# Choosing among equal maxima on GpSimd instead of VectorE, in a two-layer gated cross-attention kernel

## The chip, the cores and the metric

One of the eight cores of a Trainium2 chip runs the whole program. The metric is the time of one execution in device microseconds. TensorE multiplies matrices, VectorE and ScalarE work on what it leaves in the PSUM banks, GpSimd sees SBUF alone, and SyncE issues DMAs. Each engine takes its instructions in the order in which they stand in its own program; semaphores tie the engines together.

## The reference

For eight batches of 128 rows and 512 columns, two layers run one after the other, each of an attention and a feed-forward part with a gate and a residual. The part that matters here is the feed-forward of the first layer:

```python
inter = xf @ c1_w.T @ c2_w.T                      # xf: 128 x 512, inter: 128 x 1792
blk = inter.reshape(B * T, 56, 32)                # 56 blocks of 32
idx = jnp.argmax(blk, axis=-1) + arange(0, 1792, 32)
h = relu(einsum('bkm,bm->bk', w1[idx], xf))       # one hidden unit per block
out = einsum('bk,bkm->bm', h, w2t[idx])
```

argmax takes the first of equal maxima. The kernel forms all 1792 hidden units and multiplies them with a mask that is nonzero at the first maximum of each block. Around it stand an attention by FFT with the nine best delays per channel (layer 0), a softmax attention and a gathered feed-forward (layer 1).

## The kernel before, in words

A pipeline of ten steps t = 0 to 9 works on three batches at once: part a (first attention) on batch t, part b (the feed-forward with the mask) on batch t - 1, part c (second attention) on batch t - 2. The last feed-forward follows in two groups behind gathers, its first group inside the last step. Each engine has its own function step, in which the order of the work is written out by hand; nothing is scheduled by a planner. Steps 2 to 7 hold all three parts and are alike.

The feed-forward of part b goes over four chunks q of the 1792 units, three of 512 and one of 256. On TensorE, gate_2(q) writes inter into bank 5 and hidden(q) the hidden units into bank 6. On VectorE, mask(q) makes the mask in five instructions, each behind the one before: bmax (the block's maximum), eq (is it equal to the maximum), key (eq times a table desc that falls from 32 to 1), kmax (the block's largest key) and eq again (is the key equal to kmax). masked_hidden(q) rectifies bank 6 and multiplies it with the mask into h. TensorE transposes h into bank 4 (hidden_T(q)), ScalarE copies that to hT_hi, VectorE takes the rest as hT_lo (hidden_low(q)), and ffn_out(q) multiplies both with w2. hidden(q + 1) waits for masked_hidden(q), and gate_2(q + 1) for the first eq of chunk q.

Between these, VectorE does keys_low (kv_s, part c), corr_products (part a: the products, from which TensorE makes the correlations; ScalarE copies them to SBUF), top_nine (maximum, nmx, replacing, maximum, replacing), softmax_shift(k) (maxima nsmax for ScalarE's exponentials of group k) and top_weights (four products with a sum, a reciprocal, four scalings), whose result TensorE transposes in weights_T. TensorE's order from the start of hidden(0) on is: hidden(0), gate_2(1), query coefficients, queries, values, hidden_T(0), correlations, hidden(1), scores(0), gate_2(2), scores(1), ffn_out(0), hidden(2), probs_T(0), weights_T, probs_T(1), hidden_T(1), gate_2(3), scores(2) and (3), ffn_out(1) and so on.

GpSimd takes inverse roots for the four normalisations of a step (a sum, then a power with -0.5, both of one column). In steps 0 and 1 it also subtracts: the weights come in 17 pieces through three buffers, ScalarE rounds a piece (hi) and GpSimd takes the rest (lo). SyncE loads piece n when piece n - 3 is done:

```python
sp.wait_ge(*s_lo.upto(n - 3))
sp.dma_start(raw_piece(n), all_pieces[n][2]).then_inc(s_raw[n % 3].sem, 16)
```

TensorE waits for the pieces that it needs: in step 1 ffn_out(0) for pieces 6 and 7, hidden(2) for 8 and 9, ffn_out(1) for 10 and 11, hidden(3) for 12, ffn_out(2) for 13 and 14, ffn_out(3) for 15.

## Time and profile before

| | |
|---|---|
| median of 3 runs | 470.94 us (469.12 to 471.27) |
| profiled execution | 468.71 us, span of its instructions 466.3 us |
| TensorE busy | 406.7 us, 87% of the span |
| VectorE busy | 336.1 us, 72%, 840 instructions |
| ScalarE busy | 226.6 us, 49% |
| GpSimd busy | 81.4 us, 17%, 102 instructions |
| mean granted TensorE clock | 0.96 of full speed |

Busy time is the sum over the span; an engine can be busy and still not be what the others wait for. In the profile TensorE is PE, VectorE DVE, ScalarE ACT, GpSimd POOL. Matmul ends are modelled, so neighbouring rows of PE overlap. A row of a timeline gives the start from the span's beginning, the time, the line, the operation with its tiles, and in brackets the idle time ahead of it with what ended it.

### The profile page before, as it was taken

Reading aid. Unit: us, or ns where it says so; the run is one execution under the profiler, and the core shown is the slowest. Engines: PE = TensorE matmul, PEld = TensorE weight load, DVE = VectorE, ACT = ScalarE, POOL = GpSimd, SP = SyncE. Lnnn points to the kernel's source line nnn. Section 1 sums busy time; section 2 is a strip of 40 time slices with the busy share of each in tenths; the row PEclk is TensorE's granted clock in tenths of the full one; section 3 lists DMA queues with packets and bytes.
Section 4 is the critical chain, followed back from the end, with each engine's and each line's share of the span. In section 5 each row is a group of like instructions: output and inputs, shape, how many; then the busy total and the mean of one; then the engine's idle time right before and its main releaser. Section 6 shows DMA issues by size and latency. Waiting matters only on the chain.

```text
span 466.3 us, 7062 instructions
## 1 busy us (share of the span) xinstructions
PE 406.7 (87%) x2424; PEld 293.7 (63%) x2424; DVE 336.1 (72%) x840; ACT 226.6 (49%) x618; POOL 81.4 (17%) x102
## 2 busy tenths in 40 slices
PE   4165969899999999999999999999999899696985
PEld 2133746677667766676667666866776677573763
DVE  3744997689778977897789778977997765632531
ACT  5522423455355525462646163717371445596852
POOL 1935069100020002000200020011001300100153
PEclk9668988999999999999999999999999999898998
DMA  8641146000110111010101010201011531100251
GB/s 293 194 138 45 46 135 174 4 1 14 56 45 1 27 44 45 2 42 27 45 1 59 11 45 2 67 2 46 0 25 62 187 158 46 46 1 1 79 167 70
DMA packets 19106, 28.62 MB, mean 61 GB/s; under 512 B 1664, under 2 KB 10880, under 8 KB 19072
## 3 DMA queue, kind: packets, MB, share of 16 engines
q1 hardware_dynamic: 8496, 16.98, 11.6%
q0 software_dynamic: 1552, 6.42, 4.0%
q10 hardware_dynamic: 9024, 4.79, 3.3%
q8 instruction: 19, 0.31, 0.3%
q14 instruction: 15, 0.12, 0.1%
HBM read 22.02 MB, written 6.29 MB: 61 GB/s over the span
## 4 chain that ended last, share of the span: by engine, by line
PE 72%; DVE 9%; ACT 9%; issue 5%; POOL 1%; ACTq 0%; DVEq 0%; POOLq 0%
PE bank L839 17%; PE bank L819 12%; PE bank L738 10%; PE bank L876 6%; PE bank L786 5%; PE bank L914 5%; PE bank L781 3%; PE bank L768 3%; PE bank L754 3%; PE bank L866 2%; PE bank L889 2%; DVE work L1110 2%; ACT work L488 2%; ACT work L490 2%; PE bank L922 1%
## 5 line engine op out<-in xcount | busy, mean ns | idle before, releaser
L412 POOL TENSOR_TENSOR vare<-mv,eps 128x1 f32<-128x1 f32 x32 | 6.5, 202 | 334.9 <-DVE mv L1068 334.9
L559 ACT ACTIVATE probs_all<-bank,nsmax 128x128 f32<-128x128 f32 x128 | 45.1, 378 | 35.4 <-DVE nsmax L1191 35.4
L524 ACT ACTIVATE hT_hi<-bank 128x512 fp32r<-128x512 f32 (+1 forms) x32 | 17.3, 541 | 84.2 <-PE bank L738 84.2
L839 PE MATMUL bank<-w_hi,hT_hi 128*128 128x512 f32 x112 | 41.4, 487 | 1.3 <-ACT hT_hi L524 1.1
L426 POOL TENSOR_TENSOR w_lo<-probs_all,w_hi 128x1024 fp32r<-128x1024 f32 x14 | 33.7, 2410 | 21.2 <-ACT w_hi L605 20.5
L819 PE MATMUL bank<-w_hi,x1T_hi 128*128 128x512 f32 (+1 forms) x128 | 33.8, 385 | 0.3 <-DVE x1T_lo L1232 0.3
L876 PE MATMUL bank<-ckv,qT 128*128 128x512 f32 x64 | 32.6, 609 | 0.1
L839 PE MATMUL bank<-w_hi,hT_lo 128*128 128x512 f32 x112 | 31.5, 398 | 1.3 <-DVE hT_lo L1239 1.3
L738 PE MATMUL bank<-ident,probs_all 128*128 128x128 f32 x192 | 29.4, 277 | 3.6 <-ACT probs_all L559 3.6
L1191 DVE TENSOR_REDUCE nsmax<-bank 128x4 f32<-128x512 f32 x32 | 21.5, 688 | 15.0 <-PE bank L876 14.8
L839 PE MATMUL bank<-w_lo,hT_hi 128*128 128x512 f32 x112 | 31.7, 400 | 0.0
L819 PE MATMUL bank<-w_hi,x1T_lo 128*128 128x512 f32 (+1 forms) x128 | 31.0, 364 | 0.0
L819 PE MATMUL bank<-w_lo,x1T_hi 128*128 128x512 f32 (+1 forms) x128 | 30.9, 363 | 0.0
L839 PEld LDWEIGHTS bank<-w_hi,hT_hi 128*128 128x128 f32 x112 | 20.8, 193 | 15.8 <-issue 11.6
L786 PE MATMUL bank<-work,inv 128*128 128x512 f32 x64 | 29.3, 600 | 0.0
L738 PEld LDWEIGHTS bank<-ident,probs_all 128*128 128x128 f32 x192 | 23.1, 142 | 8.7 <-ACT probs_all L559 5.1
L1123 DVE TENSOR_TENSOR work<-bank,work 128x512 f32<-128x512 f32 x32 | 20.0, 684 | 10.9 <-PE bank L781 10.9
L559 ACT ACTIVATION_READ_ACCUMULATOR probs_all<-bank,nsmax 128x1 f32 x128 | 27.7, 216 | 0.0
L738 PE MATMUL bank<-ident,ffn 128*128 128x128 f32 x144 | 23.1, 280 | 3.7 <-DVE ffn L1072 3.5
L839 PEld LDWEIGHTS bank<-w_hi,hT_lo 128*128 128x128 f32 x112 | 21.5, 193 | 6.5 <-DVE hT_lo L1239 1.7
L1239 DVE TENSOR_TENSOR hT_lo<-bank,hT_hi 128x512 fp32r<-128x512 f32 (+1 forms) x32 | 19.8, 619 | 7.9 <-ACT hT_hi L524 6.9
L819 PEld LDWEIGHTS bank<-w_hi,x1T_hi 128*128 128x128 f32 x128 | 21.1, 188 | 6.6 <-issue 3.3
(142 smaller groups left out, 951.7 us busy)
## 6 DMA issues: line engine op xcount, KB each, us to landing
probs_all<-in_w SPq DMA_DIRECT2D x14, 512.0 KB, 3.7
scratch<-probs_all ACTq DMA_DIRECT2D x16, 256.0 KB, 2.3
ctx_in<-in_ctx SPq DMA_DIRECT2D x8, 256.0 KB, 3.2
x_and_x<-in_x SPq DMA_DIRECT2D x8, 256.0 KB, 3.7
qT<-in_ctx_t SPq DMA_DIRECT2D x8, 256.0 KB, 2.7
probs_all<-in_c2r SPq DMA_DIRECT2D x2, 448.0 KB, 8.1
inv<-in_inv SPq DMA_DIRECT2D x1, 384.0 KB, 6.7
fwd<-in_fwd ACTq DMA_DIRECT2D x1, 256.0 KB, 3.4
```

Of the source, the lines that this page charges most:

```text
L426: i = pool.tensor_tensor(lo, raw, hi.bitcast(F32), ALU.subtract)
L524: act.activation(hT_hi[:, 0:n], bank[4][:, 0:n], ACT.Copy).then_inc(b_hT.sem, 1)
L559: e = act.activation(pr[:, k % 2, r, :], bank[2 + k % 2][:, r * P:(r + 1) * P], ACT.Exp, bias=nsmax[:, k, r:r + 1], accum_out=sums[:, k, r ...
L738: m = pe.transpose(dst[:, k * P:(k + 1) * P], src[:, k * P:(k + 1) * P], ident[:])
L786: m = pe.matmul(bank[1][:], inv[:, 2 + j, :], xo[:, j, :], start=j == 0, stop=j == 3)
L819: m = pe.matmul(bank[6][:, 0:n], x[:, k, :], w[:, k, k0:k0 + n], start=j == 0, stop=j == len(passes) - 1)
L839: m = pe.matmul(bank[7][:], x[:, k * P:(k + 1) * P], w[:, k0 // P + k, :], start=q == 0 and j == 0, stop=q == nq - 1 and j == len(passes) - 1)
L876: pe.matmul(bank[2 + k % 2][:], qT[:, k, :], ckv[:].rearrange("p r t -> p (r t)"), start=True, stop=True)\
L914: m = pe.matmul(up_bank(v, pair)[:, r * UT:(r + 1) * UT], w[:, g, 2 * pair + r, :], x[:, v, :], start=j == 0, stop=j == len(passes) - 1)
L1123: m = dve.tensor_tensor(xo[:, 2 * j + k, :], bank[1 - j][:], kf[:, 2 * j + k, :], ALU.mult)
L1191: dve.tensor_reduce(nsmax[:, k, :], bank[2 + k % 2][:].rearrange("p (r t) -> p r t", t=P), AX, ALU.max, negate=True).then_inc(c_max.sem, 1)
L1239: dve.tensor_tensor(hT_lo[:, 0:n], bank[4][:, 0:n], hT_hi[:, 0:n].bitcast(F32), ALU.subtract)\
```

## The change

The choice among equal maxima moves. VectorE's mask(q) keeps bmax and the first eq. A new function of GpSimd, first_of_equals(q), does the rest in eight instructions, each behind the one before: eq times a table whose entries are powers of four, falling within the block; five halvings that add the upper half of each block to the lower until one sum is left; half of that sum (kmax); and kmax minus the weighted eq. The result is negative at the first maximum alone. The table is made once, in step 1, by a power of 4.0 with 32 columns; its load shrinks from 512 to 32 columns.

eq gets two buffers by the parity of q, which lets mask(q + 1) write while the mask of q is still made or in use. masked_hidden(q) now multiplies bank 6 with (mask < 0) and rectifies no longer. ScalarE's copy of the transposed h becomes a Relu, and hidden_low takes the maximum with 0 ahead of its subtraction.

On VectorE, masked_hidden(0) moves behind corr_products and mask(1), and mask(2) moves ahead of softmax_shift(0) and top_weights, right behind masked_hidden(1). On GpSimd the four calls of a step stand between the first root and the second; in step 1 the splits of the remaining pieces stand between the four calls. TensorE's and ScalarE's order stays.

```diff
-        desc = sb("desc", [P, CH], BF16)
+        desc = sb("desc", [P, BLK], BF16)
...
-        eq = sb("eq", [P, CH], BF16)
+        eq = sb("eq", [P, 2, CH], BF16)
...
 # gpsimd, step
-                if fill == 1:
-                    split(*range(7, NPIECES))
+                if b:
+                    for q, ends in enumerate((10, 12, 15, NPIECES)):
+                        first_of_equals(q, t - 1)
+                        if fill == 1:
+                            split(*range((7, 10, 12, 15)[q], ends))
...
+            def first_of_equals(q, s):
+                n = CHUNKS[q][1]
+                nb = n // BLK
+                if q == 0 and s == 0:
+                    pool.memset(key[:, 0:BLK], 4.0).then_inc(s_wt.sem, 1)
+                    pool.wait_ge(s_desc.sem, 16)
+                    pool.wait_ge(s_wt.sem, 1)
+                    pool.tensor_tensor(desc[:], key[:, 0:BLK], desc[:], ALU.pow).then_inc(s_wt.sem, 1)
+                    pool.wait_ge(s_wt.sem, 2)
+                pool.wait_ge(*b_eq.upto(s, q + 1))
+                pool.wait_ge(*b_sel.upto(s, q))
+                pool.tensor_tensor(blocks(key[:, 0:n]), blocks(eq[:, q % 2, 0:n]),
+                                   desc[:].unsqueeze(1).to_broadcast([P, nb, BLK]), ALU.mult).then_inc(b_key.sem, 1)
+                pool.wait_ge(*b_key.upto(s, q + 1))
+                of, at = blocks(key[:, 0:n]), 0
+                for level, width in enumerate((16, 8, 4, 2, 1)):
+                    to = eq[:, q % 2, at:at + nb * width].rearrange("p (b k) -> p b k", k=width)
+                    pool.tensor_tensor(to, of[:, :, 0:width], of[:, :, width:2 * width], ALU.add).then_inc(b_half.sem, 1)
+                    pool.wait_ge(*b_half.upto(s, 5 * q + level + 1))
+                    of, at = to, at + nb * width
+                pool.tensor_scalar(kmax[:, 0:nb], of[:, :, 0], 0.5, None, ALU.mult).then_inc(b_kmax.sem, 1)
+                pool.wait_ge(*b_kmax.upto(s, q + 1))
+                pool.tensor_tensor(blocks(eq[:, q % 2, 0:n]), wide(kmax, nb), blocks(key[:, 0:n]), ALU.subtract)\
+                    .then_inc(b_sel.sem, 1)
...
 # scalar, hidden_T
-                act.activation(hT_hi[:, 0:n], bank[4][:, 0:n], ACT.Copy).then_inc(b_hT.sem, 1)
+                act.activation(hT_hi[:, 0:n], bank[4][:, 0:n], ACT.Relu).then_inc(b_hT.sem, 1)
...
 # vector, mask
-                dve.tensor_tensor(blocks(eq[:, 0:n]), blocks(bank[5][:, 0:n]), wide(bmax), ALU.is_equal)\
+                dve.tensor_tensor(blocks(eq[:, q % 2, 0:n]), blocks(bank[5][:, 0:n]), wide(bmax, nb), ALU.is_equal)\
                     .then_inc(b_eq.sem, 1)
-                dve.wait_ge(*b_eq.upto(s, q + 1))
-                dve.tensor_tensor(key[:, 0:n], eq[:, 0:n], desc[:, 0:n], ALU.mult).then_inc(b_key.sem, 1)
-                dve.wait_ge(*b_key.upto(s, q + 1))
-                dve.tensor_reduce(kmax[:, 0:nb], blocks(key[:, 0:n]), AX, ALU.max).then_inc(b_kmax.sem, 1)
-                dve.wait_ge(*b_kmax.upto(s, q + 1))
-                dve.tensor_tensor(blocks(eq[:, 0:n]), blocks(key[:, 0:n]), wide(kmax), ALU.is_equal)\
-                    .then_inc(b_sel.sem, 1)
...
 # vector, masked_hidden
-                dve.scalar_tensor_tensor(out=h[:, 0:n], in0=bank[6][:, 0:n], scalar=0.0, in1=eq[:, 0:n],
-                                         op0=ALU.max, op1=ALU.mult).then_inc(b_h.sem, 1)
+                dve.scalar_tensor_tensor(out=h[:, 0:n], in0=eq[:, q % 2, 0:n], scalar=0.0, in1=bank[6][:, 0:n],
+                                         op0=ALU.is_lt, op1=ALU.mult).then_inc(b_h.sem, 1)
...
 # vector, hidden_low
-                dve.tensor_tensor(hT_lo[:, 0:n], bank[4][:, 0:n], hT_hi[:, 0:n].bitcast(F32), ALU.subtract)\
+                dve.scalar_tensor_tensor(out=hT_lo[:, 0:n], in0=bank[4][:, 0:n], scalar=0.0,
+                                         in1=hT_hi[:, 0:n].bitcast(F32), op0=ALU.max, op1=ALU.subtract)\
                     .then_inc(b_hTl.sem, 1)
```

VectorE's order before, in a steady step from mask(0) on. kv_s is keys_low, ffn<-bank,eq masked_hidden(0), work<-bank,work corr_products, and the last two rows begin mask(1):

```order
L1152 TENSOR_REDUCE bmax<-bank 128x16
L1154 TENSOR_TENSOR eq<-bank,bmax 128x512
L1157 TENSOR_TENSOR key<-eq,desc 128x512
L1159 TENSOR_REDUCE kmax<-key 128x16
L1161 TENSOR_TENSOR eq<-key,kmax 128x512
L1184 TENSOR_TENSOR kv_s<-bank,kv_s 32x128 x2
L1169 SCALAR_TENSOR_TENSOR ffn<-bank,eq 128x512
L1079 TENSOR_TENSOR work<-bank,work 128x512 x2
L1152 TENSOR_REDUCE bmax<-bank 128x16
L1154 TENSOR_TENSOR eq<-bank,bmax 128x512
```

The same stretch of VectorE after, up to the start of top_nine (MAX); ffn<-eq,bank is masked_hidden(0):

```order
L1188 TENSOR_REDUCE bmax<-bank 128x16
L1190 TENSOR_TENSOR eq<-bank,bmax 128x512
L1213 TENSOR_TENSOR kv_s<-bank,kv_s 32x128 x2
L1119 TENSOR_TENSOR work<-bank,work 128x512 x2
L1188 TENSOR_REDUCE bmax<-bank 128x16
L1190 TENSOR_TENSOR eq<-bank,bmax 128x512
L1198 SCALAR_TENSOR_TENSOR ffn<-eq,bank 128x512
L1126 MAX mx<-work 128x8 x4
```

masked_hidden(0) has moved from ahead of corr_products to behind the first two instructions of mask(1).

VectorE's order before, in the same step from hidden_low(0) (hT_lo) to mask(2); nsmax is softmax_shift, L1110 to L1117 are top_weights:

```order
L1239 TENSOR_TENSOR hT_lo<-bank,hT_hi 128x512
L1169 SCALAR_TENSOR_TENSOR ffn<-bank,eq 128x512
L1191 TENSOR_REDUCE nsmax<-bank 128x4 x2
L1110 SCALAR_TENSOR_TENSOR work,z<-work 128x128 x4
L1114 RECIPROCAL rz<-z 128x4
L1117 TENSOR_SCALAR work<-work,rz 128x128 x4
L1152 TENSOR_REDUCE bmax<-bank 128x16
L1154 TENSOR_TENSOR eq<-bank,bmax 128x512
```

The same stretch of VectorE after:

```order
L1268 SCALAR_TENSOR_TENSOR hT_lo<-bank,hT_hi 128x512
L1198 SCALAR_TENSOR_TENSOR ffn<-eq,bank 128x512
L1188 TENSOR_REDUCE bmax<-bank 128x16
L1190 TENSOR_TENSOR eq<-bank,bmax 128x512
L1220 TENSOR_REDUCE nsmax<-bank 128x4 x2
L1150 SCALAR_TENSOR_TENSOR work,z<-work 128x128 x4
L1154 RECIPROCAL rz<-z 128x4
L1157 TENSOR_SCALAR work<-work,rz 128x128 x4
```

The two instructions of mask(2) have moved from behind top_weights to ahead of softmax_shift(0).

GpSimd's order after, in step 1 from the table (desc<-key,desc) to mask 1; w_lo are pieces 7 to 9, key<-eq,desc begins a first_of_equals, the L478 rows are halvings:

```order
L467 TENSOR_TENSOR desc<-key,desc 128x32
L471 TENSOR_TENSOR key<-eq,desc 128x512
L478 TENSOR_TENSOR eq<-key 128x256
L478 TENSOR_TENSOR eq<-eq 128x128
L478 TENSOR_TENSOR eq<-eq 128x64
L478 TENSOR_TENSOR eq<-eq 128x32
L478 TENSOR_TENSOR eq<-eq 128x16
L481 TENSOR_SCALAR kmax<-eq 128x16
L483 TENSOR_TENSOR eq<-kmax,key 128x512
L434 TENSOR_TENSOR w_lo<-probs_all,w_hi 128x1024
L434 TENSOR_TENSOR w_lo<-probs_all,w_hi 128x2x512 x2
L471 TENSOR_TENSOR key<-eq,desc 128x512
```

Before, the ten subtractions of pieces 7 to 16 followed each other with nothing between; now mask 0 stands ahead of piece 7 and mask 1 behind piece 9.

## Rows read from the trace of the kernel before

**Rows 1.** The page's part 4: the chain that ended last, shares by engine.

```profile
PE 72%; DVE 9%; ACT 9%; issue 5%; POOL 1%; ACTq 0%; DVEq 0%; POOLq 0%
```

**Rows 2.** Stretches: one steady step (window, its us; busy us of each engine, PEclk, DMA).

```profile
229.40:275.50 46.10, 44.58 (x264) 32.72 (x264) 38.38 (x100) 22.56 (x69) 3.25 (x9) 1.00 0.10 29
```

**Rows 3.** Waits in a steady step, 222 to 268 (us total, times, longest).

```profile
POOL vare L412 <- DVE mv L1068: 42.5, 3, 37.8
DVE kv_s L1184 <- ACT cq L541: 1.1, 1, 1.1
```

**Rows 4.** TensorE's timeline, same step (start us, us, line, operation).

```profile
236.66 0.60 PE L738 MATMUL bank<-ident,ffn 128*128 128x128 f32 x4
249.82 0.60 PE L738 MATMUL bank<-ident,work 128*128 128x128 f32 x4
```

**Rows 5.** VectorE's timeline, same step.

```profile
230.99 0.69 DVE L1154 TENSOR_TENSOR eq<-bank,bmax 128x512 bf16<-128x512 f32 x1
...
235.35 0.69 DVE L1169 SCALAR_TENSOR_TENSOR ffn<-bank,eq 128x512 f32<-128x512 f32 x1
...
237.87 0.69 DVE L1154 TENSOR_TENSOR eq<-bank,bmax 128x512 bf16<-128x512 f32 x1
...
240.38 0.87 DVE L1086 MAX8 mx<-work 128x8 f32<-128x128 f32 x4
241.29 0.17 DVE L1089 TENSOR_SCALAR nmx<-mx 128x4 f32<-128x4 f32 x1
...
244.70 0.68 DVE L1239 TENSOR_TENSOR hT_lo<-bank,hT_hi 128x512 fp32r<-128x512 f32 x1
...
245.89 1.28 DVE L1191 TENSOR_REDUCE nsmax<-bank 128x4 f32<-128x512 f32 x2
...
248.26 0.88 DVE L1117 TENSOR_SCALAR work<-work,rz 128x128 f32<-128x128 f32 x4
```

**Rows 6.** GpSimd: one group by form (busy, mean ns), two timeline rows.

```profile
L426 POOL TENSOR_TENSOR w_lo<-probs_all,w_hi 128x1024 fp32r<-128x1024 f32 x14 | 33.7, 2410 | 21.2 <-ACT w_hi L605 20.5
...
226.26 0.19 POOL L412 TENSOR_TENSOR vare<-mv,eps 128x1 f32<-128x1 f32 x1 [3.23 <-DVE mv L1068]
226.53 0.55 POOL L414 TENSOR_TENSOR rstd<-vare,neg_half 128x1 f32<-128x1 f32 x1
```

**Rows 7.** Timeline of the fill: GpSimd's splits, VectorE's nmx and product.

```profile
15.01 0.35 DVE L1089 TENSOR_SCALAR nmx<-mx 128x4 f32<-128x4 f32 x1
...
58.13 7.57 POOL L426 TENSOR_TENSOR w_lo<-probs_all,w_hi 128x1024 fp32r<-128x1024 f32 x3 [12.45 <-ACT w_hi L605]
...
60.58 0.28 DVE L1110 SCALAR_TENSOR_TENSOR work<-work 128x128 f32<-128x128 f32 x1
60.79 2.50 DVE L1110 SCALAR_TENSOR_TENSOR work<-work 128x128 f32<-128x128 f32 x1
```

**Rows 8.** Timeline of step t = 1: VectorE, TensorE.

```profile
46.98 0.69 DVE L1154 TENSOR_TENSOR eq<-bank,bmax 128x512 bf16<-128x512 f32 x1
...
60.71 1.07 PE L819 MATMUL bank<-w_hi,x1T_hi 128*128 128x512 f32 x4
66.42 0.84 PE L738 MATMUL bank<-ident,work 128*128 128x128 f32 x4 [2.80 <-DVE work L1117]
```

**Rows 9.** Timeline of step t = 8: VectorE's eq(0), TensorE's hidden_T(0).

```profile
368.30 0.69 DVE L1154 TENSOR_TENSOR eq<-bank,bmax 128x512 bf16<-128x512 f32 x1
...
372.86 0.60 PE L738 MATMUL bank<-ident,ffn 128*128 128x128 f32 x4
```

**Rows 10.** Stretch with a low clock, and two ffn_out of the chain (start, us).

```profile
67.00:67.50 0.50, 0.50 (x5) 0.50 (x4) 0.50 (x1) 0.00 (x0) 0.00 (x0) 0.50 0.78 115
...
68.89 5.17 PE bank L839 x12
81.06 2.75 PE bank L839 x12
```

**Rows 11.** ScalarE's timeline, steady step: the copy of the correlations.

```profile
239.38 0.60 ACT L495 ACTIVATE work<-bank 128x512 f32<-128x512 f32 x1 [0.99 <-PE bank L768]
```

More of the change, by code:

```diff
@@ L196, in build @@
         s_desc = sig("s_desc")
+        s_wt = sig("s_wt")
         s_x = sig("s_x", 16)
@@ L239, in build @@
         b_key = sig("b_key", nq)
+        b_half = sig("b_half", 5 * nq)
         b_kmax = sig("b_kmax", nq)
@@ L290, in build, with blocks, wide @@
         s_out = sig("s_out")
+        def blocks(ap):
+            return ap.rearrange("p (b k) -> p b k", k=BLK)
+        def wide(ap, nb):
+            return ap[:, 0:nb].unsqueeze(2).to_broadcast([P, nb, BLK])
         places = [work[:].rearrange("p n d -> p (n d)"), x_and_x1[:].rearrange("p n d -> p (n d)")]
@@ L405, in _ @@
         def _(pool):
-            pool.dma_start(desc[:], desc_in).then_inc(s_desc.sem, 16)
+            pool.dma_start(desc[:], desc_in[:, 0:BLK]).then_inc(s_desc.sem, 16)
             pool.wait_ge(s_const, 2)
@@ L1146, in mask @@
                 nb = n // BLK
-                blocks = lambda ap: ap.rearrange("p (b k) -> p b k", k=BLK)
-                wide = lambda ap: ap[:, 0:nb].unsqueeze(2).to_broadcast([P, nb, BLK])
-                if q == 0 and s == 0:
-                    dve.wait_ge(s_desc.sem, 16)
                 dve.wait_ge(*b_int.upto(s, q + 1))
@@ L1284, in step @@
                     head_residual(0)
-                if b:
-                    masked_hidden(0, sb_)
                 if a:
@@ L1290, in step @@
                     mask(1, sb_)
+                    masked_hidden(0, sb_)
                 if a:
@@ L1295, in step @@
                     masked_hidden(1, sb_)
+                    mask(2, sb_)
                 if c:
@@ L1302, in step @@
                     head_inputs(5)
-                if b:
-                    mask(2, sb_)
                 if c:
```

## The prediction, made before the result was known

> **What bounds the kernel now.** I read the chain that ended last first: TensorE carries 72% of it [rows 1], so time is won or lost where TensorE waits. The stretches by step come next: six of the ten steps (t = 2 to 7) repeat with a period of 46.1 us, in which TensorE is busy 44.58 us at a granted clock of 1.00 [rows 2]. So a steady step holds 1.5 us of TensorE idleness, and any wait that I add to it is paid six times. The waits of one step show VectorE itself held up by ScalarE before keys_low (1.1 us), and GpSimd idle 37.8 us in a row [rows 3]. The two timelines of the step then give the places where VectorE is only just in time: masked_hidden(0) starts at 235.35 and hidden_T(0), which needs it, follows on TensorE at 236.66 [rows 4, 5]; top_weights ends at 249.1 and the transposes of its result start at 249.82 [rows 4, 5].
>
> **What is taken away.** Three VectorE instructions per chunk. From eq(1) at 237.87 to the MAX at 240.38 are 2.51 us [rows 5]; without the 0.72 of eq itself the three take 1.8 us, over four chunks some 6.7 us of a step. None of it stands on TensorE's chain by itself. In chunk 0 it becomes idleness, as keys_low behind it waits for ScalarE [rows 3].
>
> **What GpSimd takes over.** The trace has no bf16 operation and no halving on GpSimd, so I bound them by its nearest rows. A two-input operation of 128x1024 takes 2.41 us and one of 128x1 0.19 us [rows 6]: 0.19 plus 2.17 ns a column. The eight instructions of a 512 chunk then take 1.30, five halvings of 0.75, 0.47, 0.33, 0.26 and 0.22, 0.22, and 1.30, together 4.85 us; each waits for the one before, with 0.08 us from end to start as between the two root operations [rows 6], so 5.4 us, plus 0.1 at each end. The 256 chunk is 3.8 us. A step asks 20 us of GpSimd, and 37.8 are free [rows 3], so the roots are not delayed. Lower bound: no cost per column, eight times 0.19 and the hops, 2.1 us; upper bound: half as dear again, 8.0 us, for the 3-D patterns. I take 5.4, as two-input rows of the same engine are near.
>
> **Steady step, first stall.** eq(0) ends at 231.68 [rows 5], so sel(0) is there at 237.2. But VectorE comes later: masked_hidden(0), at 235.35 before, used to stand ahead of corr_products and mask(1), of which eq(1) started 2.52 behind it, at 237.87 [rows 5]. Now it stands behind these, so they move up by its 0.61 (eq(1) to 237.26) and it takes the last place, 237.87, ending 238.55. hidden_T(0) moves from 236.66 to 238.6: **+1.9 us**, set by VectorE's order alone, as long as the chain on GpSimd stays below 6.1 us.
>
> First the row, then a rule that speaks against this change. The three instructions cost VectorE 1.8 us [rows 5], and their stand-in 5.4 by GpSimd's rows, three times as much. The Trainium skill, page "GPSIMD Engine Reference", section 3, calls VectorE roughly twice as fast for ordinary elementwise work; twice would be 3.6 us, an estimate. Here that changes nothing, since both lie under 6.1; only the loss of step t = 8 below would shrink from 2.4 to 0.6, and the sum from 42 to 40.
>
> **Steady step, second stall.** The correlations and their copy go along by 1.9: the copy ended at 239.98 [rows 11] and now ends at 241.9, so top_nine starts at 241.95 instead of 240.38. Inside it the nmx operation now meets GpSimd at work, and the fill shows what that costs: nmx took 0.35 us [rows 7] instead of 0.17 [rows 5], and a product of top_weights, two inputs in SBUF, took 2.50 us instead of 0.28 while GpSimd worked on its 2.5 us instructions [rows 7]. VectorE stood still until GpSimd's instruction ended. In the new step the final subtract of mask 1 runs from 242.1 to 243.4 and nmx comes at 242.86: 0.5 us. top_nine ends at 246.8 (4.32 of its own, 240.38 to 244.70 [rows 5]). hidden_low(0) and masked_hidden(1) take 1.2 as before; then stand the two operations of mask(2), 1.3 us, that used to come behind top_weights. softmax_shift(0) starts at 249.3 (before 245.89), and top_weights, which ended 3.25 behind that start [rows 5], would end at 252.55. GpSimd is in mask 2 by then (from 249.5), and four products and four scalings each have operands in SBUF. The fill's pattern is one wait per GpSimd instruction with two VectorE instructions between [rows 7]: the rest of the product (0.25) and halvings of 0.75 and about 0.3, so 1.2 us, to 253.8. TensorE, delayed by 1.9, would be ready at 251.76, so the weights' transposes go from 249.82 to 253.85: **+4.0 us in all for the step**. Nothing later brings it back, since TensorE is continuous from there on. Bounds: +2.3 with no blocking at all, +5.6 if top_weights waits for the end of mask 2 (255.4). Six steps: 24 us, 14 to 34.
>
> **Step t = 8** has no correlations to wait for: eq(0) ends at 368.99, sel(0) comes at 374.5 and hidden_T(0) at 375.25 instead of 372.86 [rows 9]: 2.4 us, from 0 (a chain of 2.1 is hidden) to 5.
>
> **Step t = 1** also splits weights on GpSimd, which did pieces 9 to 11 from 58.13 on [rows 7], with 7 and 8 far ahead. Now mask 0 comes before piece 7 and mask 1 behind piece 9. eq(0) ends at 47.67 [rows 8], sel(0) comes at 53.2, masked_hidden(0) ends at 53.9; correlations and copy 3.4 behind (as 236.66 to 239.98 above), 57.3; nmx and the four exponentials 2.4; ScalarE's copy of piece 9 1.05; its split 2.4, ending at 63.2; and only then mask 1, 5.4. masked_hidden(1) ends at 69.4, and hidden(2), at 60.71 before [rows 8], starts at 69.5: +8.8. Behind it mask(2) 1.3 and top_weights 2.05, blocked some 3.3 by the splits of pieces 10 and 11 and by mask 2's product: 76.1 against 66.42 [rows 8], +9.7. The split of piece 15 and of wv stands ahead of the second root, about 1 more: **+10.5**, from 8 to 16. The upper end is the power table: 32 columns of pow, of which one costs 0.55 against 0.19 for an addition [rows 6]; 0.6 us at the least, 32 times 0.36 or 11.7 at the most. Up to 6.6 hides before eq(0); I take it as hidden, 5 more if not.
>
> **Edits at nothing.** ScalarE's Relu for Copy and hidden_low's maximum are on the same tiles and engines, with one PSUM operand as before; the instruction order shows no further table load. The mask with the is_lt is the same form as before. The smaller table load ends before t = 1. If they cost 0.1 us each, ScalarE's and VectorE's idleness in the second half of the step covers it.
>
> **The clock.** After TensorE had been idle 2.80 us [rows 8] its granted clock stood at 0.50, the lower of its levels, and one ffn_out took 5.17 us instead of 2.75 [rows 10]; with the 0.7 us gaps of the steady steps it stayed at 1.00 [rows 2]. My stalls of 1.9 and 1.6 us lie between. I charge two thirds of one fall of 2.4 us in half of the steps with stalls: 5 us, from 0 to 34 (a fall at each of 14 stalls).
>
> **Sum.** 24 + 2.4 + 10.5 + 5 = 42 us on the profiled execution of 468.71 us: 510.7. That execution lies 2.2 us below the median of the runs, 470.94, so the forecast for the median is **513 us**, some 9% slower.
>
> **Rivals.** *GpSimd's chain is the bound* (8.0 us, the upper end): sel(0) at 239.8 costs 2.0 more per steady step, the longer blocking 0.7, t = 8 2.6 and t = 1 5: 24 more, 537. For it: unknown patterns; against: rows of the same engine are linear. Chance 0.14. *Order only*: no blocking by the short instructions and no fall of the clock: 14 + 2.4 + 10.5 = 27, 498. For it: most of the instructions are short; against: [rows 7]. Chance 0.14. *Faster*: VectorE's relief shortens TensorE's own waits on VectorE, 1.5 us a step [rows 2], in seven steps 10 us, 460. It decides the case if hidden_T(0) still starts by 236.7, for which masked_hidden(0) would have to start by 236.1; against it two instructions of corr_products and two of mask(1) stand ahead, and keys_low waits for ScalarE anyway [rows 3]. Chance 0.04. *No change* (TensorE absorbs the stalls in idleness that its modelled ends hide): 471, chance 0.03. *Worse than all*: a fall at every stall and a long table, 42 + 29 + 5, 547; chance 0.04. The forecast's own case, about 500 to 525, has 0.61.
>
> **Numbers.** The range leaves out the outer edges of both slow rivals: 492 to 538. Within 0.5% is about what a measurement of this kernel can't tell from no change; slower 0.93, same 0.03, faster 0.04.
>
> **What would show it.** In the steady step: TensorE waiting for ffn from VectorE before hidden_T(0), about 1.8 us, and for work ahead of the weights' transposes, about 1.6; masked_hidden(0) held by VectorE's order, not by eq from GpSimd; top_weights' products longer than 0.29 us; a period near 50 us; in t = 1 a gap of about 6 us before hidden(2). I am wrong if the period stays near 46, if GpSimd's eight take much less or more than 5.4, or if the first wait is named GpSimd.

## The result, and the profile after

The changed kernel takes **506.31 us** (median of 4 runs, 505.54 to 507.40) against 471.11 us (469.12 to 471.86) for the kernel before on the same chip: a ratio of **1.078 [1.075, 1.080]**. The forecast was 513 us, from 492 to 538. The profiled execution has a span of 503.8 us. The first two lines are the page's busy times and its chain that ended last:

```profile
PE 415.4 (82%) x2424; PEld 299.3 (59%) x2424; DVE 285.9 (57%) x744; ACT 225.7 (45%) x618; POOL 215.4 (43%) x360
...
PE 52%; DVE 21%; ACT 10%; issue 7%; POOL 7%; DMA 1%; ACTq 0%; POOLq 0%; DVEq 0%
```

VectorE is busy for 50 us less than before and GpSimd for 134 us more. Yet VectorE's share of the chain has risen from 9% to 21% [rows 1]: less work, but more of it stands where TensorE waits.

Stretches of the new kernel follow, cut where TensorE starts gate_1 of a step. A row has the window, its us, the busy us of TensorE, of its weight loads (PEld), of VectorE, ScalarE and GpSimd, the granted clock, and the DMAs' share and GB/s. They are step 1, step 4, step 5, and from step 8 to the end.

```profile
43.54:101.09 57.55, 41.01 (x159) 28.85 (x158) 29.37 (x75) 16.62 (x27) 43.52 (x47) 0.85 0.27 81
...
198.64:248.93 50.29, 46.38 (x265) 34.28 (x264) 32.53 (x87) 22.42 (x69) 19.38 (x41) 0.97 0.08 27
248.93:297.71 48.78, 44.74 (x265) 32.64 (x264) 32.56 (x87) 22.41 (x69) 19.39 (x41) 1.00 0.08 28
...
396.44:503.80 107.36, 84.57 (x646) 63.01 (x646) 41.34 (x84) 57.71 (x159) 34.65 (x55) 0.94 0.22 76
```

The same cuts of the kernel before, step 1 and from step 8 on (its steady step is in [rows 2]):

```profile
43.17:88.22 45.05, 37.82 (x160) 27.20 (x158) 37.20 (x84) 16.62 (x27) 21.63 (x13) 0.92 0.35 104
...
364.84:466.30 101.46, 83.19 (x646) 61.93 (x646) 47.80 (x96) 57.79 (x159) 18.78 (x23) 0.95 0.24 81
```

So step 1 costs 12.5 us more and the end from step 8 on 5.9. Steps 2 to 7 run from 101.09 to 396.44, 295.35 us against 276.62 before (88.22 to 364.84): 18.7 more. The start costs 0.4. Together these are the 37.5 us between the spans.

**Steady step.** TensorE in step 5, which answers to [rows 4]:

```profile
260.65 0.66 PE L778 MATMUL bank<-ident,ffn 128*128 128x128 f32 x4 [1.78 <-DVE ffn L1198]
...
274.52 0.66 PE L778 MATMUL bank<-ident,work 128*128 128x128 f32 x4 [0.78 <-DVE work L1157]
```

Both waits are the ones forecast, and both are for VectorE: 1.78 us ahead of hidden_T(0), 0.78 ahead of weights_T. VectorE in the same step (to [rows 5]), then GpSimd with mask 0, the end of mask 1 and one halving of mask 2:

```profile
259.31 0.69 DVE L1190 TENSOR_TENSOR eq<-bank,bmax 128x512 bf16<-128x512 f32 x1
259.92 0.68 DVE L1198 SCALAR_TENSOR_TENSOR ffn<-eq,bank 128x512 f32<-128x512 bf16 x1
...
264.67 0.28 DVE L1129 TENSOR_SCALAR nmx<-mx 128x4 f32<-128x4 f32 x1
...
271.91 0.28 DVE L1150 SCALAR_TENSOR_TENSOR work<-work 128x128 f32<-128x128 f32 x1
...
272.12 0.29 DVE L1150 SCALAR_TENSOR_TENSOR work<-work 128x128 f32<-128x128 f32 x1
...
272.33 0.76 DVE L1150 SCALAR_TENSOR_TENSOR work<-work 128x128 f32<-128x128 f32 x1
...
273.55 0.91 DVE L1157 TENSOR_SCALAR work<-work,rz 128x128 f32<-128x128 f32 x4
```

```profile
253.81 1.17 POOL L471 TENSOR_TENSOR key<-eq,desc 128x512 bf16<-128x512 bf16 x1 [2.31 <-DVE eq L1190]
255.06 0.67 POOL L478 TENSOR_TENSOR eq<-key 128x256 bf16<-128x256 bf16 x1
...
257.64 1.04 POOL L483 TENSOR_TENSOR eq<-kmax,key 128x512 bf16<-128x512 bf16 x1
...
263.88 1.04 POOL L483 TENSOR_TENSOR eq<-kmax,key 128x512 bf16<-128x512 bf16 x1
...
272.12 0.82 POOL L478 TENSOR_TENSOR eq<-key 128x256 bf16<-128x256 bf16 x1
```

GpSimd ends mask 0 at 258.68, 4.87 us after it began. masked_hidden(0) starts at 259.92, directly behind eq(1) on VectorE, with no idle time ahead of it: it waits for its turn, not for GpSimd. Later the third product of top_weights takes 0.76 us instead of 0.28 while GpSimd does the first halving of mask 2, and that halving takes 0.82 instead of 0.67.

In steps 4 and 6 the clock falls besides. In step 4:

```profile
210.36 1.05 PE L778 MATMUL bank<-ident,ffn 128*128 128x128 f32 x4 [1.78 <-DVE ffn L1198]
```

This is hidden_T(0), and it takes 1.05 us instead of 0.66: from 210.5 to 212.0 the granted clock is 0.50, the lower of the two levels.

**Step 1.** GpSimd from the table to mask 1 and its last split, then VectorE, then TensorE (to [rows 7, 8]):

```profile
41.51 5.43 POOL L467 TENSOR_TENSOR desc<-key,desc 128x32 bf16<-128x32 bf16 x1
...
52.99 4.77 POOL L434 TENSOR_TENSOR w_lo<-probs_all,w_hi 128x1024 fp32r<-128x1024 f32 x2
61.86 2.38 POOL L434 TENSOR_TENSOR w_lo<-probs_all,w_hi 128x1024 fp32r<-128x1024 f32 x1 [4.09 <-ACT w_hi L645]
64.31 1.15 POOL L471 TENSOR_TENSOR key<-eq,desc 128x512 bf16<-128x512 bf16 x1
...
92.58 1.28 POOL L432 TENSOR_TENSOR wv_s<-probs_all,wv_s 64x512 fp32r<-64x512 f32 x1
```

```profile
69.18 0.69 DVE L1198 SCALAR_TENSOR_TENSOR ffn<-eq,bank 128x512 f32<-128x512 bf16 x1 [5.81 <-POOL eq L483]
...
71.76 2.45 DVE L1150 SCALAR_TENSOR_TENSOR work<-work 128x128 f32<-128x128 f32 x1
...
94.88 0.55 DVE L1112 TENSOR_SCALAR ffn<-x_and_x,mv,rstd 128x512 f32<-128x512 f32 x1 [2.64 <-POOL rstd L422]
```

```profile
69.97 2.04 PE L859 MATMUL bank<-w_hi,x1T_hi 128*128 128x512 f32 x4 [5.36 <-issue]
...
76.57 0.66 PE L778 MATMUL bank<-ident,work 128*128 128x128 f32 x4 [1.76 <-DVE work L1157]
...
95.81 1.22 PE L879 MATMUL bank<-w_hi,hT_lo 128*128 128x512 f32 x2 [2.06 <-DVE hT_lo L1268]
...
97.68 3.62 PE L794 MATMUL bank<-ctx_in,fwd 128*128 128x512 f32 x4
```

GpSimd idles for 4.09 us before the split of piece 9 and only then begins mask 1. masked_hidden(1) waits 5.81 us for it, and hidden(2) behind it starts after 5.36 us of idleness. Its first pass then takes 2.04 us instead of the 1.07 of [rows 8]: the granted clock is 0.50 from 69.9 to 73. At the end the splits of piece 15 and of wv (90.14 to 93.86) hold up the second root, VectorE's normalisation waits 2.64 us for that, and hidden_low(3), which TensorE needs, stands behind it. Behind its wait of 2.06 us TensorE goes at a clock of 0.50 to the end of the step: the last row takes 3.62 us, where it took 1.88 before.

**Step 8.** GpSimd, VectorE and TensorE (to [rows 9]):

```profile
402.49 0.94 POOL L490 DMA_INDIRECT work<-scratch,idx  x1 [0.30 <-issue]
...
403.44 1.17 POOL L471 TENSOR_TENSOR key<-eq,desc 128x512 bf16<-128x512 bf16 x1
```

```profile
408.34 0.69 DVE L1198 SCALAR_TENSOR_TENSOR ffn<-eq,bank 128x512 f32<-128x512 bf16 x1 [3.60 <-POOL eq L483]
```

```profile
409.08 1.11 PE L778 MATMUL bank<-ident,ffn 128*128 128x128 f32 x4 [4.67 <-DVE ffn L1198]
409.85 2.05 PE L859 MATMUL bank<-w_hi,x1T_hi 128*128 128x512 f32 x4
```

The pass of hidden(1) in the last row, in the kernel before:

```profile
373.22 1.18 PE L819 MATMUL bank<-w_hi,x1T_hi 128*128 128x512 f32 x4
```

eq(0) was ready at 400.58, but GpSimd was issuing the four DMAs of gather(0) until 403.43. Mask 0 began behind them. After the wait of 4.67 us the granted clock is 0.50 from 409 to 411, and hidden(1)'s first pass takes 2.05 us instead of 1.18.

### The profile page after: what moved, and what is told of

It reads as the page before. It is cut to its first block, busy times and chain, and to the rows that moved or that the text cites. A ratio compares the mean times of both kernels' runs of the same rounds, so it can differ in the third digit from the quotient of the medians.

```text
span 503.8 us, 7253 instructions
## 1 busy us (share of the span) xinstructions
PE 415.4 (82%) x2424; PEld 299.3 (59%) x2424; DVE 285.9 (57%) x744; ACT 225.7 (45%) x618; POOL 215.4 (43%) x360
## 4 chain that ended last, share of the span: by engine, by line
PE 52%; DVE 21%; ACT 10%; issue 7%; POOL 7%; DMA 1%; ACTq 0%; POOLq 0%; DVEq 0%
PE bank L879 11%; PE bank L778 10%; PE bank L954 4%; PE bank L826 4%; PE bank L808 4%; PE bank L916 4%; PE bank L859 3%; PE bank L794 3%; DVE work L1150 3%; PE bank L821 3%; POOL w_lo L434 2%; DVE ffn L1198 2%; DVE work L1157 2%; DVE work L1119 2%; DVE nsmax L1220 2%
## 5 line engine op out<-in xcount | busy, mean ns | idle before, releaser
L471 POOL TENSOR_TENSOR key<-eq,desc 128x512 bf16<-128x512 bf16 (+1 forms) x32 | 33.3, 1042 | 100.7 <-DVE eq L1190 99.0
L778 PE MATMUL bank<-ident,ffn 128*128 128x128 f32 x144 | 25.3, 299 | 22.2 <-DVE ffn L1198 18.7
L478 POOL TENSOR_TENSOR eq<-eq 128x16 bf16<-128x16 bf16 (+4 forms) x128 | 37.2, 290 | 10.0
L859 PE MATMUL bank<-w_hi,x1T_hi 128*128 128x512 f32 (+1 forms) x128 | 35.6, 402 | 5.7 <-issue 5.4
L778 PEld LDWEIGHTS bank<-ident,ffn 128*128 128x128 f32 x144 | 18.5, 152 | 27.5 <-DVE ffn L1198 21.7
L483 POOL TENSOR_TENSOR eq<-kmax,key 128x512 bf16<-128x512 bf16 (+1 forms) x32 | 29.9, 935 | 2.7
L859 PEld LDWEIGHTS bank<-w_hi,x1T_hi 128*128 128x128 f32 x128 | 22.1, 197 | 12.5 <-issue 9.6
```

The costliest lines, as they stand in the source:

```text
L471: pool.tensor_tensor(blocks(key[:, 0:n]), blocks(eq[:, q % 2, 0:n]), desc[:].unsqueeze(1).to_broadcast([P, nb, BLK]), ALU.mult).then_inc(b ...
L478: pool.tensor_tensor(to, of[:, :, 0:width], of[:, :, width:2 * width], ALU.add).then_inc(b_half.sem, 1)
L483: pool.tensor_tensor(blocks(eq[:, q % 2, 0:n]), wide(kmax, nb), blocks(key[:, 0:n]), ALU.subtract)\
L778: m = pe.transpose(dst[:, k * P:(k + 1) * P], src[:, k * P:(k + 1) * P], ident[:])
L859: m = pe.matmul(bank[6][:, 0:n], x[:, k, :], w[:, k, k0:k0 + n], start=j == 0, stop=j == len(passes) - 1)
```

## The experiments

Theory: the steady step loses to VectorE's order, and to products that wait for GpSimd; step 1 to splits that stand ahead of a mask; step 8 to the gather ahead of the mask. Rivals: the length of GpSimd's chain is the bound everywhere; VectorE is slowed wherever GpSimd works; freed time goes to falls of the clock. The kernel before had medians of 469.4 to 469.8 us on the chips of these runs. So ratios are compared, with 1.078 for the change.

### mask(2) back behind top_weights

```diff
                     masked_hidden(1, sb_)
-                    mask(2, sb_)
...
                 if d:
                     head_inputs(5)
+                if b:
+                    mask(2, sb_)
```

> Only the place of mask(2) on VectorE changes: it goes back behind top_weights. Theory (VectorE's order and two products that wait for GpSimd make the second stall): softmax_shift(0) starts 1.3 us earlier in the step, top_weights runs while GpSimd is idle (its third product 0.29 us again instead of 0.76), and the 0.78 us that TensorE waits for the weights in each of the six steady steps go; with a similar part of step 1 the time falls from 506.3 by about 5 us, to 501. Mask 2 is then made later, by about 274.1 to 279.0 in the step that began at 248.93, against masked_hidden(2) at 279.1 now: if that does not fit, up to 0.4 us of each step come back. Rival (VectorE is slowed by GpSimd's work wherever the two meet): the loss moves to the instructions that mask 2 meets next, and the time stays at 506.

Measured: 500.7 us, ratio 1.067 [1.064, 1.070]. A steady step, weights_T in it, and a row from TensorE's last step:

```profile
245.44:293.22 47.78, 44.51 (x265) 32.67 (x264) 32.14 (x87) 22.52 (x69) 18.99 (x41) 1.00 0.09 28
```

```profile
270.09 0.60 PE L778 MATMUL bank<-ident,work 128*128 128x128 f32 x4
...
464.06 0.42 PE L954 MATMUL bank<-w_hi,w_lo 128*128 128x256 f32 x1
```

The wait for the weights is gone and the step is 1.00 us shorter. None of steps 2 to 7 has a lowered clock any more, as steps 4 and 6 had (50.29 and 50.23 us, clock 0.97), though the wait of 1.78 us ahead of hidden_T(0) is still in each of them. But in the last part rows of 0.28 us now take 0.42, at a clock of 0.50 from 463 to 466, and the stretch from step 8 on is 110.2 us instead of 107.4; step 1 grew by 1.3. So the total met the expected 501 by gains and losses that were not expected.

### masked_hidden(0) ahead of mask(1)

```diff
-                    mask(1, sb_)
                     masked_hidden(0, sb_)
+                    mask(1, sb_)
```

> Only masked_hidden(0) moves on VectorE, to between corr_products and mask(1). Theory (the first stall is VectorE's order): GpSimd's mask 0 ends at 258.68 and corr_products at 258.6 in the step that began at 248.93, so hidden_T(0) starts at 259.4 instead of 260.65; the wait ahead of it falls from 1.78 to about 0.6 us, six steps give 7 us, and step 1 nothing, as there GpSimd ends last: 499 to 500. Rival (the length of GpSimd's chain is what the first stall waits for): hidden_T(0) stays where it is, 506; the wait would be named GpSimd.

Measured: 497.93 us, ratio 1.061 [1.058, 1.065]. VectorE and TensorE in a steady step:

```profile
252.14 0.69 DVE L1198 SCALAR_TENSOR_TENSOR ffn<-eq,bank 128x512 f32<-128x512 bf16 x1
```

```profile
252.88 0.66 PE L778 MATMUL bank<-ident,ffn 128*128 128x128 f32 x4 [0.59 <-DVE ffn L1198]
```

The wait fell from 1.78 to 0.59 us, as expected, and the step to 47.46. The first stall was VectorE's order. The 0.59 that remain are the end of mask 0 and of corr_products, which nearly coincide. Here too steps 2 to 7 have no fall of the clock, and the stretch from step 8 on grew to 110.3 us.

### Step 1: mask 1 ahead of the split of piece 9

```diff
-                    for q, ends in enumerate((10, 12, 15, NPIECES)):
+                    for q, ends in enumerate((9, 12, 15, NPIECES)):
...
-                            split(*range((7, 10, 12, 15)[q], ends))
+                            split(*range((7, 9, 12, 15)[q], ends))
```

> Only step 1 changes on GpSimd: mask 1 is made ahead of the split of piece 9 instead of behind it. Theory (in step 1 hidden(2) waits for mask 1, which stands behind a split that waits for ScalarE): mask 1 runs at about 57.9 to 62.7 instead of 64.3 to 69.2, the split of piece 9 at 62.8 to 65.2, and hidden(2), which needs both, starts at 65.3 instead of 69.97; of these 4.7 us, 4 to 5 are seen at the end, 501 to 502. Rival (step 1 is bounded by GpSimd's sum of work, ten splits and four masks, in whatever order): mask 2 and the splits behind it end as late as before, less than 1 us is gained, 505 to 506.

Measured: 504.22 us, ratio 1.073 [1.070, 1.077]. Step 1, and hidden(2) in it:

```profile
43.27:95.23 51.96, 40.19 (x159) 29.37 (x158) 29.65 (x72) 16.62 (x27) 43.06 (x46) 0.87 0.30 90
```

```profile
65.35 1.08 PE L859 MATMUL bank<-w_hi,x1T_hi 128*128 128x512 f32 x4
```

hidden(2) starts at 65.35 without a wait, and the step gives 5.6 us. Of these only about 2 arrive. Steps 3, 5 and 7 are now 1.4 to 1.5 us longer than in the changed kernel (50.14, 50.20 and 49.96 us), steps 4 and 6 as much shorter, and the stretch from step 8 on 2.9 longer, though nothing was edited there: one fall of the clock more in the steady steps (0.97 in steps 3, 5 and 7) and a lower clock at the end (0.91 instead of 0.94). The mechanism stands; the expected total does not.

### Step 8: the gather behind the masks

```diff
-            pipeline(step, first_part)
+            pipeline(step)
...
 # gpsimd, step, behind the four masks
+                if t == NB:
+                    first_part()
```

> Only step 8 changes on GpSimd: the four DMAs of gather(0), which stand ahead of mask 0, are issued behind mask 3. Theory (mask 0 waits for GpSimd's issue of the gather): mask 0 starts at 400.7 instead of 403.44, hidden_T(0) at 406.3 instead of 409.08, and the time falls by 2 to 3 us, to 503.5 to 504. Rival (the last feed-forward, which needs the gathered rows, is what ends last): the gather comes some 25 us later and the gain is lost, 506 or more.

Measured: 504.0 us, ratio 1.073 [1.070, 1.076]. hidden_T(0) in step 8, which began at 397.06:

```profile
406.93 0.66 PE L780 MATMUL bank<-ident,ffn 128*128 128x128 f32 x4 [1.89 <-DVE ffn L1200]
```

That is 9.87 us into the step instead of 12.64 (409.08 less 396.44): 2.8 us back. After this shorter wait hidden(1)'s first pass takes 1.17 us again, without a fall of the clock. The gain arrives: the stretch from step 8 on is 104.04 us instead of 107.36. Before the change hidden_T(0) came at 8.02.

### The four moves together

> The four moves of the earlier runs together (mask(2) behind top_weights, masked_hidden(0) ahead of mask(1), mask 1 ahead of the split of piece 9 in step 1, gather(0) behind the masks in step 8); all work stays where the change put it. Theory (the loss is a matter of order): the steady step falls from 48.78 us by the 1.32 and the 1.00 that the two moves gave alone, to 46.5; step 1 from 57.55 to about 52; the stretch from step 8 on by 2 to 3; no fall of the clock in the steady steps: 478 to 481, that is 2% above the kernel before instead of 7.5%. Rival (the parts do not add, since a stall that goes makes room for another, or for a fall of the clock elsewhere, as the run with the move in step 1 showed): 488 or more.

Measured: 487.23 us, ratio 1.038 [1.035, 1.042]. The steady step is 46.56 us as expected, with a clock of 1.00, but step 1 is 55.55 instead of 52, and the total misses the expected 478 to 481. VectorE's last product and GpSimd's start of mask 2 there:

```profile
67.94 2.43 DVE L1152 SCALAR_TENSOR_TENSOR work<-work 128x128 f32<-128x128 f32 x1
```

```profile
72.96 1.15 POOL L473 TENSOR_TENSOR key<-eq,desc 128x512 bf16<-128x512 bf16 x1 [2.73 <-issue]
```

In step 1 top_weights stands still for two splits, in two products of 2.49 and 2.43 us. With mask(2) behind it GpSimd gets its input late, idles for 2.73 us, and its later splits are late in turn. So the move of mask(2) conflicts there with the splits; alone it had made step 1 1.3 us longer.

### Without the halvings

```diff
                 for level, width in enumerate((16, 8, 4, 2, 1)):
                     to = eq[:, q % 2, at:at + nb * width].rearrange("p (b k) -> p b k", k=width)
-                    pool.tensor_tensor(to, of[:, :, 0:width], of[:, :, width:2 * width], ALU.add).then_inc(b_half.sem, 1)
-                    pool.wait_ge(*b_half.upto(s, 5 * q + level + 1))
-                    of, at = to, at + nb * width
+                    pass
```

> The five halvings are left out, so that the mask is no longer nonzero at the first maximum of a block; all else is as after the change. GpSimd's eight instructions become three, 2.6 us instead of 4.87. Theory (VectorE's order sets the steady step, GpSimd's masks set steps 1 and 8): hidden_T(0) still waits 1.78 us in a steady step, for masked_hidden(0) that starts directly behind mask(1), and the step stays within 0.5 us of 48.78; step 1 falls by 4 to 6 us and step 8 by 2: 497 to 500. Rival (the length of GpSimd's chain is the bound of every step): the steady step falls by 2 us as well, 486.

Measured: 499.13 us, ratio 1.064 [1.060, 1.068]. GpSimd's last instruction of mask 0 and TensorE in a steady step:

```profile
248.03 1.04 POOL L481 TENSOR_TENSOR eq<-kmax,key 128x512 bf16<-128x512 bf16 x1
```

```profile
253.26 0.66 PE L776 MATMUL bank<-ident,ffn 128*128 128x128 f32 x4 [1.78 <-DVE ffn L1196]
```

GpSimd is done 4.2 us before hidden_T(0) starts, and TensorE waits the same 1.78 us; the steady step is 48.60, 0.18 less. Step 1 falls by 7.0 us, to 50.58 (4 to 6 were expected), step 8 and what follows by 1.0 (2 were expected). So the rival of the chain's length falls for the steady step and holds for step 1.

### GpSimd waits for top_weights before mask 2

```diff
+                        if q == 2 and a and fill is None:
+                            pool.wait_ge(*a_w.upto(t))
```

> One wait is added on GpSimd, in steps 2 to 7: mask 2 does not begin before top_weights has ended. Theory (products of top_weights wait for GpSimd's instructions): the third product takes 0.28 us again instead of 0.76, the wait ahead of the weights' transposes falls from 0.78 to about 0.3 us, the steady step by 0.5 to 48.3; mask 2 ends at 279.4 instead of 276.1 in the step that began at 248.93, 0.3 late for VectorE, which TensorE does not feel before 280.9: 503 to 504, less if a fall of the clock goes with it. Rival (the 0.76 has another cause, such as the read of the accumulator): it stays, and nothing is gained, 506.

Measured: 504.04 us, ratio 1.073 [1.070, 1.077]. The product and TensorE:

```profile
269.91 0.28 DVE L1152 SCALAR_TENSOR_TENSOR work<-work 128x128 f32<-128x128 f32 x1
```

```profile
271.59 0.66 PE L780 MATMUL bank<-ident,work 128*128 128x128 f32 x4 [0.26 <-DVE work L1159]
```

With VectorE's order unchanged the product takes 0.28 us again, the wait falls from 0.78 to 0.26, the step to 48.25. That is the price of meeting GpSimd: 0.5 us a step. One fall of the clock is left in steps 2 to 7: it stands in step 7 (49.44 us, 0.97), where hidden_T(0) takes 1.11 us behind its wait of 1.79.

### Chunk 0 on VectorE, chunks 1 to 3 on GpSimd

```diff
+        def on_gpsimd(q, s):
+            return q > 0 and s > 0
...
 # vector, mask: behind the first eq
+                if on_gpsimd(q, s):
+                    return
 # then key, kmax and eq, as before the change
...
 # vector, step
+                    masked_hidden(0, sb_)
                     corr_products(sa)
                     mask(1, sb_)
-                    masked_hidden(0, sb_)
```

> Chunk 0 of every step, and all of step 1, is chosen on VectorE as before the change, in before's order; chunks 1 to 3 of the later steps are chosen on GpSimd as after the change. VectorE's first two chunk operations are as before but for the product with the table, which is spread from 32 columns. Theory (VectorE has 3 us to wait in chunk 0 in any case, and TensorE's remaining waits are not VectorE's load): the steady step is 46.1 us again and the time that of the kernel before within 0.5%, 468 to 472, although VectorE has 5 us less to do in each step. Rival 1 (VectorE's relief shortens TensorE's waits): up to 1 us a step, 460 to 464. Rival 2 (GpSimd at work slows VectorE wherever the two meet): 0.5 us or more a step, 473 or above.

All of step 1 is chosen on VectorE too, and mask(2) stands behind top_weights again, which the cut above leaves out.

Measured: 471.17 us, ratio 1.004 [1.002, 1.006]. Its steady step:

```profile
227.30:273.50 46.20, 44.70 (x265) 32.69 (x264) 34.28 (x90) 22.53 (x69) 14.75 (x33) 1.00 0.10 29
```

VectorE has 4 us less to do than in [rows 2], and TensorE's step is 0.1 us longer; from step 8 on it loses another 1.5 (102.97 against 101.46). So VectorE's relief in these three chunks, most of what the change buys, is worth nothing here.

### The conflict in step 1 removed

Against the kernel with the four moves:

```diff
+                if b and t == 1:
+                    mask(2, sb_)
                 if c:
                     softmax_shift(0, sc)
...
-                if b:
+                if b and t > 1:
                     mask(2, sb_)
```

> The kernel with the four moves, but with mask(2) of step 1 left ahead of top_weights; only step 1 differs from that run. There mask 2 began on GpSimd at 72.96, after 2.73 us of idleness, as VectorE came to it only when top_weights had waited for two splits; with the move in step 1 alone it began at 69.94. Theory (the moves did not add because mask(2) behind top_weights is wrong in step 1, where the splits hold top_weights up): step 1 falls from 55.55 to about 52 us and the time from 487.2 to about 484. Rival (falls of the clock take what is gained, wherever the order frees it): step 1 is shorter, but the time stays at 486 to 488.

Measured: 482.51 us, ratio 1.026 [1.023, 1.030]; step 1 takes 51.91 us. The conflict explains most of the miss of the four moves, whose expected 478 to 481 is still not reached. The trace is of the longest of the four executions, 485.76 us, which began step 1 2.0 us later than the one of the four moves for no reason that the edit gives. Against the kernel before it has lost 6.9 us in step 1, 3.1 in steps 2 to 7 and 5.5 from step 8 on: even in this order the change costs time.

### ScalarE's copies in another order, without and with the split work

```diff
-            def context_copies(s):
+            def context_copies(s, js):
...
-                for j in range(2):
+                for j in js:
...
                 if a:
-                    context_copies(sa)
+                    context_copies(sa, (0,))
                 if c:
                     latents(sc)
+                if a:
+                    context_copies(sa, (1,))
```

> The kernel before the change, with one move on ScalarE: latents (the copies that keys_low waits for) stand between the two halves of context_copies instead of behind both. Theory (TensorE's remaining wait in the first half of the steady step, 0.67 us for kv_s, is ScalarE's, 1.1 us late for VectorE, and has nothing to do with VectorE's load): the wait goes, 0.6 to 0.7 us in each of six steps, 465 to 466. Rival (what the two copies leave late, the second half of the context coefficients, becomes the next wait): no gain, 469 to 470.

> The kernel with chunk 0 chosen on VectorE and chunks 1 to 3 on GpSimd, with the same move on ScalarE as in the run with the kernel before. Theory (VectorE's load in chunks 1 to 3 is on no path): it gains the same 4 us as the kernel before with that move, from 471.2 to 467, and so stays some 0.3 to 0.5% above it. Rival (VectorE's relief counts once ScalarE is out of the way): it gains more than the kernel before does and ends below it, 464 or less.

Measured: the kernel before with this move 462.96 us, ratio 0.987 [0.984, 0.990]; the kernel with chunks 1 to 3 on GpSimd and this move 464.68, ratio 0.990 [0.987, 0.993]. A steady step of the first, then of the second:

```profile
223.41:268.38 44.97, 44.15 (x265) 32.78 (x264) 38.35 (x99) 22.39 (x69) 3.19 (x9) 1.00 0.09 30
```

```profile
226.18:271.24 45.06, 44.24 (x264) 32.77 (x263) 34.27 (x90) 22.40 (x69) 14.69 (x33) 1.00 0.10 30
```

Both steps gain 1.1 us, more than the 0.67 expected. It equals VectorE's wait of 1.1 us for ScalarE [rows 3], which is gone: keys_low starts 6.74 us into the step instead of 7.84. Relieving VectorE adds nothing even then. The first is 1.3% faster than the kernel before, and needs nothing of the change.

## Why the prediction was right, and where not

**Direction and size.** The sum was 42 us on the profiled execution; 37.5 came (503.8 against 466.3). The four terms did not all hold. Steps 2 to 7 lost 18.7 us, falls of the clock among them, where 24 and most of the 5 for the clock were forecast; step 1 lost 12.5 where 10.5 was forecast, and step 8 with what follows 5.9 where 2.4 was. These misses have opposite signs, so the total lies closer than its terms, and that much is luck.

**First stall, right.** Forecast 1.9 us, set by VectorE's order as long as GpSimd's chain stays below 6.1. hidden_T(0) starts 1.94 us later into the step, behind a wait of 1.78, with the chain at 4.87 (forecast 5.4). The runs with masked_hidden(0) moved and without halvings show that the order decides it.

**Second stall, mis-sized.** The mechanism was right in both parts, as the runs with mask(2) moved and with GpSimd held back show. But the terms "0.5 us" at nmx and "1.2 us" in top_weights were too large. nmx lost 0.11: the subtraction of mask 1 that it met ended at 264.92, 0.25 us after nmx began, as GpSimd's chain was shorter than forecast. The 1.2 us came from "the fill's pattern", one wait for each GpSimd instruction, and that is the step of the prediction that failed: in the fill the instructions met were splits of 2.4 us, here short ones. The term counted the rest of mask 2's product and two halvings; only the halving of 256 columns held anything up, one product, for 0.48 us. The first product took 0.28 us beside mask 2's product, and the four scalings 0.91 beside the shorter halvings, against 0.88 before [rows 5]. Together with 0.24 us by which the copy came sooner, the stall was 0.78 us instead of the 2.1 of the sum (253.85 less 251.76; the list of signs gives it as 1.6, which does not fit that sum), and the step +2.7 instead of +4.0.

**Step 1, right up to its last term.** hidden(2) was forecast 8.8 us late and came 8.9 late (26.43 into the step against 17.54); weights_T 9.7, and came 9.8. The table took 5.43 us and was hidden. On the way two misses cancelled: the copy of the correlations ended 14.8 us into the step instead of 14.1, and mask 1 took 4.84 us instead of 5.4. "About 1 more" at the end was too little: the split of piece 15 and of wv held up the second root until 94.77, TensorE stood for 2.06 us before the last pass, on top of 1.13 before ffn_out(3), and went on at the lower clock: 12.5 instead of 10.5.

**Step 8, a cause missed.** The 2.4 us counted GpSimd's chain alone. The four indirect DMAs of the gather, on GpSimd ahead of mask 0, stood in the trace of before at 367 to 372 us and were not counted. hidden_T(0) came 4.6 us later into the step instead of 2.4; the run with the gather moved takes 2.8 back and leaves 1.85. The remaining 1.3 of the 5.9 stand directly behind it, in the rows at the lower clock: from the start of hidden_T(0) to that of scores(0) are 4.54 us instead of 3.20.

**Clock.** Forecast 5 us over all steps with stalls. Two of the six steady steps show a fall of 1.5 us each, step 8 one of 1.3, and step 1, which had one before, has three stretches at 0.50, behind waits of 3.33, 5.36 and 2.06 us. In steps 4 and 6 the fall stands directly behind the first stall. But the stall alone does not decide it: the same 1.78 us in steps 2, 3, 5 and 7, and in all six steps of the run with mask(2) moved, leave the clock at 1.00. The runs with mask(2) or masked_hidden(0) moved have no fall in steps 2 to 7, the run with GpSimd held back has one, and the run without halvings two. In six of the runs the stretch from step 8 on has a mean clock of 0.91 or 0.92 instead of 0.94. Which steps a fall hits stays open.

**The rule weighed in the prediction.** The eight instructions take 4.87 us for the 1.8 that VectorE's three took, 2.7 times as much. The Trainium skill, page "GPSIMD Engine Reference", section 3, has VectorE roughly twice as fast for elementwise work. The rows decided for more, and in the steady step neither mattered.

On the waiting products the trace shows one thing more: the product of 2.45 us that starts at 71.76 in step 1 ends when GpSimd's split does, at 74.1, while masked_hidden, with one operand in PSUM, keeps its 0.69 beside GpSimd's work. The Trainium skill, page "SBUF — State Buffer", section "Who interferes with whom", says that a VectorE instruction with two SBUF inputs contends with a GpSimd instruction that reads SBUF, and that who issues first decides who waits. The trace agrees on the product that waits. That the halving, which starts at 272.12 with the second product, grew from 0.67 to 0.82 would fit the other direction; no run here isolates that.

## What to carry to other kernels

Work taken off a busy engine pays only where that engine is waited for; find the releaser of each wait of the bounding engine first, which here was ScalarE's order of copies. When a step moves to another queue, list everything that stands in that queue at that point, DMAs and rare steps included, for the first and the last iteration as well as the steady one. A move that is right in the steady step can be wrong in the fill, so judge each by its own stretch.

## What was not expected of the hardware

Power on GpSimd is dear: 32 bf16 columns took 5.43 us, 0.17 us a column, where a multiplication of 512 columns took 1.17. And a removed stall is not always gained: with 5.6 us saved in step 1, some 2 arrived, as the granted clock fell in other steps (50.14 us at 0.97 against 48.74 at 1.00 for the same work). Why it fell there no run shows.
